# x loaded in two loads of 64 partitions from two queues, in a decayed graph layer with layer norm

### What is the reference?

```python
# x 8192x64, adj 8192x8192 (0 or 1, fp32), weight 64x64, bias 64
support = x @ weight
mask = (adj != 0).astype(support.dtype)
rank = jnp.cumsum(mask, axis=1)
deg = rank[:, -1:]
k = jnp.minimum(deg, 100.0)
pos = rank - (deg - k)
w = mask * jnp.where(pos > 0, 0.5 ** (k - pos), 0.0)
out = w @ support + bias
return layernorm(x + out)          # over the last axis, eps 1e-5
```

### What does the change do?

The load of all 128 partitions of `x_cols` becomes two: partitions 0 to 63 with the first half of the columns, from the SyncE queue ahead of the adjacency loads as before, and partitions 64 to 127 with the second half, from the ScalarE queue ahead of weight and bias. Each has a semaphore, and TensorE and GpSimd wait for both.

```diff
--- before.py
+++ after.py
@@ -147,7 +147,7 @@
         tables_made = sem("tables_made")
         rows_cleared = sem("rows_cleared")
         w_loaded = sem("w_loaded")
-        cols_loaded = sem("cols_loaded")
+        cols_loaded = [sem(f"cols_loaded{h}") for h in range(2)]
         bias_loaded = sem("bias_loaded")
         x_left_made = sem("x_left_made")
         sup_summed = sem("sup_summed")
@@ -245,8 +245,7 @@
                                          adj_blocks[c * SLABS + slab, :, p, 2 * k + b, :])\
                               .then_inc(left_loaded, 16)
 
-            sp.dma_start(x_cols[:, :], x_columns.rearrange("d (h n) -> h d n", n=HALF))\
-              .then_inc(cols_loaded, 16)
+            sp.dma_start(x_cols[0:D, :], x_columns[:, 0:HALF]).then_inc(cols_loaded[0], 16)
             for u in range(len(units)):
                 load(u)
                 if u % PAIRS == X_LOAD:
@@ -304,7 +303,8 @@
             for t in rows:
                 pool.memset(t[:, :], 0.0).then_inc(rows_cleared, 1)
             pool.wait_ge(consts_made, CONSTS)
-            pool.wait_ge(cols_loaded, 16)
+            for h in range(2):
+                pool.wait_ge(cols_loaded[h], 16)
             for c in CS:
                 for h in range(2):
                     if c + h > 0:
@@ -376,6 +376,7 @@
 
         @block.scalar
         def _(act):
+            act.dma_start(x_cols[D:P, :], x_columns[:, HALF:N]).then_inc(cols_loaded[1], 16)
             for h in range(2):
                 act.dma_start(w_sb[h * D:(h + 1) * D, :], weight).then_inc(w_loaded, 16)
             for h in range(2):
@@ -696,7 +697,8 @@
                 return [] if n < 2 else [(LO, i - 1), (HI, i - 1), (LO, i)] if n == 2 else [(LO, i)]
 
             pe.wait_ge(w_loaded, 32)
-            pe.wait_ge(cols_loaded, 16)
+            for h in range(2):
+                pe.wait_ge(cols_loaded[h], 16)
             for s in range(0, PREPS, 2):
                 for t in range(PREP):
                     for now in (s, s + 1):
```

### Where does the old version spend its time?

One profiled execution on the slowest core, in us unless ns is written; L12 is line 12 of the kernel. 1 busy time (PEld: TensorE's weight loads), 2 busy tenths in 40 slices (PEclk: granted clock), 3 DMA queues, 4 the chain that ended last, 5 costly groups with the idle time before them and its releaser, 6 DMA issues.

```text
span 756.0 us, 8517 instructions
## 1 busy us (share of the span) xinstructions
PE 632.1 (84%) x2802; PEld 261.8 (35%) x2855; DVE 539.4 (71%) x717; ACT 566.6 (75%) x541; POOL 133.6 (18%) x192
## 2 busy tenths in 40 slices
PE   0008499987998999998999899998999999989993
PEld 0007133332333443333333433333333533333332
DVE  0005877766777779877777789877776799867775
ACT  0001759875988978997888788996989789988882
POOL 2003011111111123211111123111111132111111
PEclk9999789998999999999999999999999999999998
DMA  8914699999999999999999989999999999999940
GB/s 230 217 53 172 262 430 425 426 356 424 427 425 424 411 337 400 423 377 425 426 426 423 404 334 389 431 363 425 427 422 426 404 380 420 426 372 425 421 178 28
DMA packets 25101, 275.85 MB, mean 365 GB/s; under 512 B 6882, under 2 KB 6882, under 8 KB 8290
## 3 DMA queue, kind: packets, MB, share of 16 engines
q1 hardware_dynamic: 20162, 273.16, 90.2%
q0 software_dynamic: 4576, 2.11, 1.0%
q10 hardware_dynamic: 320, 0.03, 0.0%
HBM read 272.66 MB, written 2.10 MB: 363 GB/s over the span
## 4 chain that ended last, share of the span: by engine, by line
PE 47%; DMA 20%; DVE 12%; another core or an unknown queue 8%; issue 6%; ACT 4%; SPq 1%; DVEq 0%; POOLq 0%; POOL 0%; ACTq 0%
DMA adj_ring<-in_adj_blocks 20%; PE count L641 18%; PE acc L669 16%; PE count L637 9%; DVE mask L442 5%; DVE mask L461 4%; ACT wts L392 3%; PE acc L684 2%; SPq L244 1%; PE count L707 1%; PE acc L707 1%; DVE support L508 1%; DVE halves L536 1%; DVE moments L540 0%
## 5 line engine op out<-in xcount | busy, mean ns | idle before, releaser
L392 ACT ACTIVATE wts<-count,shift 128x1024 uint16<-128x1024 f32 x512 | 543.5, 1112 | 104.8 <-PE count L641 91.3
L442 DVE TENSOR_SCALAR mask<-adj_ring 128x2048 bf16<-128x2048 f32 x256 | 311.1, 1226 | 139.7 <-DMA adj_ring<-in_adj_blocks 129.5
L669 PE MATMUL acc<-wts,support 128*128 128x512 bf16 x999 | 299.0, 383 | 3.4 <-DVE y L530 2.0
L461 DVE TENSOR_TENSOR mask<-mask,wts 32x1024 bf16<-32x1024 bf16 x248 | 166.9, 686 | 53.1 <-ACT wts L392 47.2
L363 POOL DMA_DIRECT2D rows<-mask x128 | 101.8, 795 | 526.0 <-DVE mask L461 501.3
L641 PE MATMUL count<-mask,count_all 128*128 128x512 bf16 x488 | 151.0, 388 | 36.8 <-DVE mask L461 35.7
L641 PE MATMUL count<-mask,count_hi 128*128 128x512 bf16 x512 | 154.6, 385 | 8.2 <-ACT wts L392 8.2
L637 PE MATMUL count<-mask,count_lo 128*128 128x512 bf16 x508 | 155.7, 388 | 2.4 <-ACT wts L392 1.3
L669 PEld LDWEIGHTS acc<-wts,support 128*128 128x128 f16 x1024 | 101.2, 99 | 126.4 <-issue 5.7
L641 PEld LDWEIGHTS count<-mask,count_all 128*128 128x128 bf16 x512 | 48.0, 99 | 106.8 <-DVE mask L461 53.9
L641 PEld LDWEIGHTS count<-mask,count_hi 128*128 128x128 bf16 x512 | 40.3, 98 | 91.0 <-ACT wts L392 59.0
(11 more groups left out here) (82 smaller groups left out, 101.5 us busy)
## 6 DMA issues: line engine op xcount, KB each, us to landing
adj_ring<-in_adj_blocks SPq DMA_DIRECT2D x126, 2048.0 KB, 15.7
adj_ring<-in_adj_blocks SPq DMA_DIRECT2D x4, 1024.0 KB, 10.0
x_cols<-in_x_columns SPq DMA_DIRECT2D x1, 2048.0 KB
rows<-mask POOLq DMA_DIRECT2D x128, 4.0 KB, 5.8
sums<-in_adj_blocks SPq DMA_DIRECT2D x32, 64.0 KB, 12.4
out<-y POOLq DMA_DIRECT2D x6, 256.0 KB, 8.3
out<-y SPq DMA_DIRECT2D x2, 256.0 KB, 2.0
w_sb<-in_weight ACTq DMA_DIRECT2D x2, 16.0 KB, 7.4
```

Source lines behind the costliest of these rows:

```text
L392: act.activation(wts[c][number(b, i) % WTS][:, :].bitcast(u16), count[c][:, :], ACT.Relu, bias=shift[:, 0:1], scale=float(OWN)).then_inc(w ...
L442: dve.tensor_scalar(mask[j][:, :, c, :], adj_ring[u % UNITS][:, 2 * k:2 * k + 2, :], 0.0, None, ALU.not_equal).then_inc(mask_ready[c], 1)
L461: dve.tensor_tensor(of, of, wts[c][e % WTS][WINDOW, :], ALU.subtract).then_inc(carried[c], 1)
L669: mm(sums_of, support[:, n, b, :, :].rearrange("p s d -> p (s d)"), wts[c][e % WTS][:, h * BANK:(h + 1) * BANK], start=b == LO and n == 0, ...
```

### How long did it take before?

| | |
|---|---|
| median of 3 runs (lowest to highest) | 758.81 us (756.61 to 761.03) |
| the profiled execution, its own time | 757.79 us |
| the profiled span | 756.0 us |
| busy: PE, ACT, DVE, POOL | 632.1, 566.6, 539.4, 133.6 us |
| DMA, mean over the span | 365 GB/s, 275.85 MB |
| the queue of x and adj (q1) | 273.16 MB, 90.2% of 16 engines' span |

### What happened to the run time?

New time over old: 0.9419, so faster.

The change made the kernel faster: a median of 714.12 us (713.34 to 715.51, 4 runs) against 757.82 us (756.61 to 761.03, 4 runs beside it), a ratio of 0.9419 with a 95% interval of 0.9383 to 0.9455, or 43.7 us. The prediction was 712 us.

The account below looks back on a forecast made before the run. The prediction took the late landing of x to hold up the start, then streaming at full DMA engines for an unchanged 630 us. Sum: 758.8 - 50 (earlier x) + 3 (given back) = 712 us, range 702 to 724.

Parts of the forecast that it names:

- Reading the two engines off the table by stage: Kernel start, 38 to 60 us: DMA share 0.13 and 54 GB/s mean two of 16 engines busy, 27 GB/s each.
- Why two engines took 59.8 us: Old load of x: about 39 us for its 2 MB, plus some 19 us for shares of four adjacency loads.
- All of it on the path: From the landing of x onward: everything later follows x, so landing some 50 us sooner is gained in full.
- The size of the shift: Kernel start: with x spread over 16 engines it lands some 50 us sooner, taken off 758.8 us.
- The landing of x: Kernel start: 2 MB on all 16 engines take 6 to 10 us, so x lands near 10 us.
- the slow end of the estimate: Loading of x: 219 GB/s, the rate of 8 to 38 us, against 345 GB/s of 3 to 8 us.
- The term given back: Adjacency ring, filling while VectorE works: up to 8 us lost at 219 GB/s, nothing at 425; 3 us counted.

### Why was the prediction right?

**The main cause.** One load of x whose source pattern has an outermost (leading) dimension of 2 ran on two of the 16 DMA engines and landed at 59.8 us; TensorE, and all that follows it, waited for x. Two loads with 64 leading rows run on all 16 and land at 13.7 us. With this split alone, on a single queue, the kernel took 710.8 us; with the second queue alone it took 773.5 us; with two queues and the same bytes cut into loads of 62 and 2 rows it took 755.1 us, against 758.9 us before. So the gain is the spreading, and it hangs on the number of rows and not on the queues.

**Reading the two engines off the table by stage.** The prediction took a DMA share of 0.13 with 54 GB/s between 38 and 60 us for two busy engines of 16. The kernel with 62 and 2 rows shows the same 0.13 and 54 GB/s in that stretch, and after the change it is gone. The packets say the same: the old load had 130 for its 128 rows, a half in one load of 64 rows 80, and a half in loads of 62 and 2 rows 68, that is one for each row and one more for each engine of each load, with 2, 16, and 2 and 2 engines. By the Trainium skill, "DMA: Bandwidth & Descriptors", section "Why a DMA increments its semaphore by 16 and not by 1", the count of engines is the largest up to 16 that divides the slowest dimension of both patterns; the runs with 2, 62 and 64 agree with it.

**Why two engines took 59.8 us, a step that was wrong.** The prediction added 39 us for the 2 MB of x on two engines and 19 us for their shares of four adjacency loads, and came to the right sum by luck. The adjacency loads did not share these engines with x: the first landed at 64.6 us, 4.8 us after x, and the second 4.8 us after that, and 4.8 us is what one such share of 0.26 MB takes on two engines. So x went first, and at 54 GB/s it would have landed near 40 us (an estimate). What cost the other 20 us is the rate. From 38 us to the landing the two engines moved 27 GB/s each; before 38 us, with all 16 at work, they moved some 1.1 MB in 37 us, about 14 GB/s each (an estimate: the 8.4 MB that the queue moved by then, less the 14 sixteenths of four adjacency loads that lie on the other engines). So two causes make up the wait, the two engines and the low early rate; only the first was changed.

**All of it on the path.** The prediction said that everything follows x, so that an earlier landing is gained in full. In all six profiles (before, after, and four variants of the load of x) the time from the first matmul of weights times support to the end is 656.4 to 659.2 us, though that matmul comes between 51.1 and 113.3 us. The span fell by 44.4 us: 42.6 by TensorE's start (59.84 to 17.22 us), 42.4 of them still there at the first matmul of weights times support, and 2.0 in the streaming behind it. That last part is within the 2.8 us by which the six profiles differ in that stretch, and no cause is given for it.

**The size of the shift, 50 us forecast and 43 measured.** Two parts were missed. The landing of x was put near 10 us and was 13.7: from 3 to 14 us the engines moved 213 to 252 GB/s, near the 219 that was the slow end of the estimate, but by 13.6 us they had moved 2.6 MB and not only the 2.1 MB of x: the rest was adjacency, whose bytes the estimate left out. And the weight was not in the sum: before the change its last piece had landed at 14.0 us, unseen because x came at 59.8, so that a start near 10 us was out of reach with it even if x had been there. Now it stood behind half of x in its queue, landed at 17.2 us and was what TensorE waited for last, 3.5 us after x. With both halves on the SyncE queue x and the weight were there at 13.9 us. Putting the weight ahead of x on the second queue did not help: x then landed at 17.6 us and the kernel took 715.9 us.

**The term given back, 3 us (0 to 8), was not there.** The prediction feared that the ring of adjacency buffers, no longer filled in advance, would make VectorE wait. After the change the low rate ended with the load of x: 409 GB/s from 14 to 20 us and 431 from 20 to 38. Between 17 and 55 us VectorE's waits for adjacency are only the first one, up to 18.43 us; its two masks from that load were done at 20.82 us, before the next result of the preparation was there for it (21.56 us). So a shift too large by 7 us, a loss of 3 us that did not come and 2 us gained in the streaming left the forecast of 712 us 2 us from the measured 714.1. That the load was late by its spreading, and that its landing was on the path, is shown; that the number is so close is luck, since the errors happened to cancel.

**What stays open.** Why the early rate, which held up x before the change too, is 213 to 257 GB/s while x is spread over 16 engines, and 219 GB/s from 8 to 38 us in the kernel before at a share of 0.96, when the kernel with 62 and 2 rows moved 322 to 343 GB/s from 3 to 20 us. With the old load on a queue of its own it was 390 to 396 GB/s from 3 to 14 us. The prediction used the low rate as a bound and no run isolates it.

### What carries over to other kernels?

When the DMA share of a stretch is a small fraction that is a whole number of sixteenths (0.13 is two) while everything waits, look at the first dimension of the load's pattern, at the source and at the destination: 64 rows ran on 16 engines, 62 rows and a leading 2 on two. Mend the shape before thinking of queues; a second queue gave nothing here, and what stood last in it, the small weight or half of x, landed at 17.2 or 17.6 us, where with both halves on the first queue all was there at 13.9 us. And when a long wait is shortened, list what else the same instruction waits for, since it can become the one that counts.

### What did the runs show that was not expected?

- Cutting 64 rows into 62 and 2 cost 40.9 us against the change (755.05 against 714.12), with no byte more: the stretch of 0.13 and 54 GB/s came back.
- A load on two engines is hurt by moving it to a queue of its own: first in line in the shared queue it landed at 59.8 us, alone in the second queue at 75.8 us, where the adjacency loads took turns with it (37 of their packets to 41 of its own between 38 and 60 us) and did not wait behind it; the kernel took 773.5 us against 758.9 us. The Trainium skill, "DMA: Bandwidth & Descriptors", section "Queues, rings and completion order", says that each engine takes its queues in turn, packet by packet; the counts of this run agree.
- That page's advice in "Rules for kernel authors" is to leave a transfer of 128 partitions whole, because both halves use the same 16 engines; here the whole one, with its leading dimension of 2, used two. The change gained 43.7 us, and the split with both halves on one queue took 710.8 us against 758.9 us.
